# An embedding tower on one core: nine one-hot tables instead of ten, a third raw tile, and ids loaded four items at a time

### What does this kernel compute?

```python
e = jnp.stack([tbl_0[ids[:, 0]], ..., tbl_25[ids[:, 25]]], axis=1)      # (2048, 26, 128)
combined = jnp.concatenate([e, r_dense_x[:, None, :]], axis=1)          # (2048, 27, 128)
interact = jnp.einsum('bfd,bgd->bfg', combined, combined)
z = interact[:, _TRIU_I, _TRIU_J]                                       # (2048, 351)
h = jnp.concatenate([z, r_dense_x], axis=1)
h = jnp.maximum(h @ W_top1 + b_top1, 0.0)                               # 479 x 512
h = jnp.maximum(h @ W_top2 + b_top2, 0.0)                               # 512 x 256
y = h @ W_top3                                                          # 256 x 1
```

### What was edited?

Nine tables are multiplied with one-hot columns, and 17 are gathered; in the last block two of the nine are gathered too, so that 19 tables are gathered there as before. The gathered tables of most tiles fall into five groups instead of four. There are three raw tiles instead of two. The host lays the ids out item by item, so one load brings those of four items, and two such buffers replace the ring of four items. These loads, and those of the weights, are issued by SyncE when all but the last gather of a chosen burst have landed. Five matmuls at the start of TensorE's queue, whose result nothing reads, are gone.

```diff
--- before.py
+++ after.py
@@ -15,13 +15,12 @@
 SLOTS = 32
 QUAD = 4
 BANK = 512
-HOT = 10
+HOT = 9
 LATE = 0
 DIRECT = 5
-WARM = 5
-LEAVE = 3
+LEAVE = 2
 BOTH = max(LATE, LEAVE)
-RAW = 2
+RAW = 3
 DENSE = 2
 RING = 3
 PIECE = 4
@@ -35,7 +34,26 @@
 LOADS_AHEAD = 3
 LOADS_AT_ONCE = 2
 IDS = 4
-WEIGHTS_FROM = 3
+IDS_RING = 2
+IDS_FROM = 1.8
+WEIGHTS_FROM = 6
+
+
+def block_orders(nh):
+
+    first = list(range(BOTH, nh)) + list(range(LATE, BOTH)) + list(range(LATE))
+    direct = first[:2 * DIRECT:2]
+    return first, [j for j in first if j not in direct] + direct, direct
+
+
+def hot_items(nh, blocks):
+
+    first, split, _ = block_orders(nh)
+    items = []
+    for h in range(blocks):
+        skipped = LATE if h == 0 else LEAVE if h == blocks - 1 else 0
+        items += [(j, h) for j in (first if h == 0 else split) if j >= skipped]
+    return items
 
 
 def build(nc, dense_t, ids, hot_ids, tables, hot_tables, w1, b1, w2, b2, w3, out):
@@ -115,14 +133,8 @@
         return sum(len(turn_groups[u]) for u in range(t % RAW, t, RAW)) + g + 1
 
 
-    used = {j: range(1 if j < LATE else 0, blocks - 1 if j < LEAVE else blocks) for j in range(nh)}
-    hot_order = list(range(BOTH, nh)) + list(range(LATE, BOTH)) + list(range(LATE))
-
-
-    direct = hot_order[:2 * DIRECT:2]
-    split_order = [j for j in hot_order if j not in direct] + direct
-    items = [(j, h * tiles_block, tiles_block) for h in range(blocks) for j in (hot_order if h == 0 else split_order)
-             if h in used[j]]
+    hot_order, split_order, direct = block_orders(nh)
+    items = [(j, h * tiles_block, tiles_block) for j, h in hot_items(nh, blocks)]
     items_of = {j: [it for it, item in enumerate(items) if item[0] == j] for j in range(nh)}
     first_item = {j: items_of[j][1 if j in direct else 0] for j in range(nh)}
     round_no = {j: n for n, j in enumerate(hot_order)}
@@ -134,7 +146,7 @@
         pieces += [(it, cut[i], cut[i + 1]) for i in range(count)]
         item_end.append(len(pieces))
     item_start = [0] + item_end[:-1]
-    j_th = [n for h in range(blocks) for n in range(len([j for j in range(nh) if h in used[j]]))]
+    j_th = [it - min(i for i, item in enumerate(items) if item[1] == first) for it, (_, first, _) in enumerate(items)]
     last_item = [max(it for it, (_, first, n) in enumerate(items) if first <= t < first + n) for t in range(tiles)]
 
     def hot_pieces(t):
@@ -254,7 +266,7 @@
         hot_lo = sb("hot_lo", [P, chunk_at[nh], P], F32R)
         weights_lo = sb("weights_lo", [P, n_kz * d1 + m1 * d2], F32R)
         weights_hi = sb("weights_hi", [P, n_kz * d1 + m1 * d2], F32R)
-        ids_wide = sb("ids_wide", [P, IDS, BLOCK], I16)
+        ids_wide = sb("ids_wide", [P, IDS_RING, IDS, BLOCK], I16)
         row_sb = {n: sb(f"row_sb{n}", [P, n]) for n in row_kinds}
         onehot = sb("onehot", [P, RING, PIECE * BLOCK], F32R)
         gram = sb("gram", [P, feats - 1, groups_block])
@@ -277,6 +289,8 @@
 
         weight_parts = [[t[0:n, k, :] for t in (w1z_hi, w1z_lo, w1z_at)] for k, n in enumerate(kz)]
         weight_parts += [[t[:, k:k + 2, :] for t in (w2_hi, w2_lo, w2_at)] for k in range(0, m1, 2)]
+        ids_loads = hot_ids.shape[0] // IDS
+        per_item = nf * tiles_block / nh
         n_loads = 2 * n_kz + m1 + 2
         n_weights = n_loads + 3
         shared_from = (tiles - 1) * n_gram
@@ -291,7 +305,8 @@
         lead_in = [[sem(f"lead_in{k}_{g}") for g in range(most_turns)] for k in range(RAW)]
         last_in = [[sem(f"last_in{k}_{g}") for g in range(most_turns)] for k in range(RAW)]
         hot_landed = [[sem(f"hot_landed{j}_{k}") for k in range(2)] for j in range(nh)]
-        ids_wide_in = [sem(f"ids_wide_in{k}") for k in range(IDS)]
+        first_ids_in = sem("first_ids_in")
+        ids_wide_in = [sem(f"ids_wide_in{k}") for k in range(IDS_RING)]
         dense_in = [sem(f"dense_in{k}") for k in range(DENSE)]
         weights_in = sem("weights_in")
         weights_rounded = sem("weights_rounded")
@@ -353,6 +368,11 @@
         def reach(eng, which, value):
             if value > 0:
                 eng.wait_ge(which, value)
+
+        def burst_landed(eng, k):
+
+            for t, f in gathers[k * BURST:(k + 1) * BURST - 1]:
+                eng.wait_ge(lead_in[t % RAW][group_of[t, f]], landed(t, group_of[t, f], False, f))
 
         def gram_copy(eng, copy, done, quads, m):
             eng.wait_ge(gram_full, m + 1)
@@ -439,12 +459,21 @@
                 sp.dma_start(dense_sb[h % DENSE][:, :], dense_t[:, h * BLOCK:(h + 1) * BLOCK]).then_inc(
                     dense_in[h % DENSE], 16)
 
-            def ids_load(it):
-                j, first, n = items[it]
-                reach(sp, piece_ready, item_end[it - IDS] if it >= IDS else 0)
-                sp.dma_start(ids_wide[:, it % IDS, 0:n * P],
-                             hot_ids[j:j + 1, first * P:(first + n) * P].to_broadcast([P, n * P])).then_inc(
-                    ids_wide_in[it % IDS], 16)
+            def ids_load(n):
+
+                k = n % IDS_RING
+                reach(sp, piece_ready, item_end[(n - IDS_RING + 1) * IDS - 1] if n >= IDS_RING else 0)
+                if n == 0:
+                    sp.dma_start(ids_wide[:, 0, 0, :], hot_ids[0:1, :].to_broadcast([P, BLOCK])).then_inc(first_ids_in, 16)
+                    return
+                sp.dma_start(ids_wide[:, k, :, :].rearrange("p i n -> p (i n)"),
+                             hot_ids.rearrange("(g i) n -> g (i n)", i=IDS)[n:n + 1, :].to_broadcast([P, IDS * BLOCK])).then_inc(
+                    ids_wide_in[k], 16)
+
+            def first_ids_rest():
+                sp.dma_start(ids_wide[:, 0, 1:, :].rearrange("p i n -> p (i n)"),
+                             hot_ids.rearrange("(g i) n -> g (i n)", i=IDS)[0:1, BLOCK:].to_broadcast([P, (IDS - 1) * BLOCK])).then_inc(
+                    ids_wide_in[0], 16)
 
             def weights_load(k):
                 if k < 2 * n_kz:
@@ -476,24 +505,32 @@
                              hot_tables[j].rearrange("(p c) d -> p c d", p=P)[:, half, :]).then_inc(hot_landed[j][k], 16)
 
             sp.dma_start(ids_sb[:, :, :], ids).then_inc(ids_in, 16)
-            early = nh - LATE
-            for n in range(early):
+            ids_load(0)
+            for n in range(nh):
                 reach(sp, piece_ready, item_start[n - LOADS_AHEAD] if n > LOADS_AHEAD else 0)
-                ids_load(n)
-                for k in range(2):
-                    half_load(2 * n + k)
+                if n % IDS == IDS - 1:
+                    ids_load(n // IDS + 1)
+                half_load(2 * n)
+                if n == 0:
+                    first_ids_rest()
+                half_load(2 * n + 1)
                 if n == 2:
                     dense_load(0)
 
-            for it in range(early, len(items)):
-                ids_load(it)
-                if it == early + 2:
-                    dense_load(1)
-                n = it - early - WEIGHTS_FROM
-                if 0 <= n < n_loads // 2:
+
+            ids_at = {int((IDS * (n - IDS_FROM) * per_item) // BURST): n for n in range((nh + 1) // IDS + 1, ids_loads)}
+            weights_at_burst = [k for k in range(WEIGHTS_FROM, len(gathers) // BURST) if k not in ids_at][:n_loads // 2]
+            for k in range(max(ids_at) + 1):
+                if k in ids_at or k in weights_at_burst:
+                    burst_landed(sp, k)
+                if k in ids_at:
+                    ids_load(ids_at[k])
+                if k in weights_at_burst:
+                    n = weights_at_burst.index(k)
                     weights_load(2 * n)
-                    sp.wait_ge(piece_ready, item_end[it - IDS] + 1)
                     weights_load(2 * n + 1)
+                    if n == 1:
+                        dense_load(1)
             sp.wait_ge(y_stored, 16 * blocks)
 
         @block.gpsimd
@@ -511,10 +548,8 @@
                 if f == turn_groups[t][g][0] and t >= RAW:
                     freed = group_of[t - RAW, min(turn_groups[t][g][-1], gathered[t - RAW] - 1)]
                     pool.wait_ge(turn_full[k], turned(t - RAW, freed))
-                if n % BURST == 0:
-                    for lead in range(max(n - BURST, 0), n - 1):
-                        tl, fl = gathers[lead]
-                        pool.wait_ge(lead_in[tl % RAW][group_of[tl, fl]], landed(tl, group_of[tl, fl], False, fl))
+                if n % BURST == 0 and n > 0:
+                    burst_landed(pool, n // BURST - 1)
                 nc.gpsimd.indirect_dma_start(
                     out=raw[k][:, f, :], out_offset=None, in_=sources[f],
                     in_offset=bass.IndirectOffsetOnAxis(ap=ids_sb[:, t, f:f + 1], axis=0),
@@ -631,10 +666,6 @@
                     last.then_inc(tail_full[kind], 1)
 
             pe.wait_ge(ident_ready, 1)
-
-            for _ in range(WARM):
-                nc.tensor.matmul(tail_ps[0][:, 0:BLOCK], ident[:, :],
```

(13 more changed lines are left out.)

### What does the profiler show before the change?

One profiled execution on the slowest core, in us unless ns is written; L12 is line 12 of the kernel. 1 busy time (PEld: TensorE's weight loads), 2 busy tenths in 40 slices (PEclk: granted clock), 3 DMA queues, 4 the chain that ended last, 5 costly groups with the idle time before them and its releaser, 6 DMA issues.

```text
span 464.5 us, 8989 instructions
## 1 busy us (share of the span) xinstructions
PE 434.6 (94%) x3428; PEld 409.0 (88%) x3428; DVE 242.4 (52%) x279; ACT 280.7 (60%) x996; POOL 252.9 (54%) x270
## 2 busy tenths in 40 slices
PE   7878998879999899999999999998999999989897
PEld 5767898769999899999999898998999998978796
DVE  4868986641566336582466614773356723411152
ACT  3444554967466674677647674775747775877652
POOL 5554465666465656555556566655654565566300
PEclk9899999999999999999999999998999999999999
DMA  5773433121222122211222212221222212111100
GB/s 174 213 210 111 109 101 84 51 59 47 62 58 62 53 59 57 61 54 43 61 55 62 59 43 71 55 61 53 56 58 52 55 51 57 41 47 46 30 1 0
DMA packets 25770, 31.16 MB, mean 67 GB/s; under 512 B 6490, under 2 KB 18976, under 8 KB 25728
## 3 DMA queue, kind: packets, MB, share of 16 engines
q0 software_dynamic: 8384, 17.19, 14.0%
q1 hardware_dynamic: 16464, 12.62, 10.0%
q10 hardware_dynamic: 880, 0.80, 0.6%
HBM read 30.57 MB, written 0.01 MB: 66 GB/s over the span
## 4 chain that ended last, share of the span: by engine, by line
PE 81%; DMA 7%; ACT 6%; issue 4%; DVE 1%; SPq 0%; ACTq 0%; DVEq 0%
PE x_ps L554 30%; PE gram_ps L568 23%; PE tail_ps L622 14%; DMA hot_in<-in_tbl 7%; PE x_ps L535 5%; PE tail_ps L601 3%; ACT gram L366 2%; PE tail_ps L592 2%; PE tail_ps L628 1%; ACT xt L348 1%; ACT z L380 1%; DVE onehot L807 1%; PE x_ps L661 0%; ACT weights_hi L770 0%; PE tail_ps L672 0%
## 5 line engine op out<-in xcount | busy, mean ns | idle before, releaser
L518 POOL DMA_INDIRECT raw<-in_tbl,ids_sb x262 | 252.0, 962 | 182.5 <-issue 91.2
L807 DVE TENSOR_TENSOR onehot<-ids_wide,row_ps 128x1024 fp32r<-128x1024 int16 (+1 forms) x175 | 195.8, 1154 | 83.3 <-PE x_ps L554 65.3
L554 PE MATMUL x_ps<-onehot,hot_hi 128*128 128x256 f32 x616 | 162.8, 299 | 12.1 <-DVE onehot L807 7.0
L366 ACT COPY gram<-gram_ps 32x104 f32<-32x104 f32 x496 | 117.9, 238 | 68.0 <-PE gram_ps L568 49.4
L554 PE MATMUL x_ps<-onehot,hot_lo 128*128 128x256 f32 x616 | 153.4, 282 | 0.0
L568 PE MATMUL gram_ps<-xt 128*128 128x108 f32 x1024 | 133.1, 276 | 2.9 <-issue 1.6
L554 PEld LDWEIGHTS x_ps<-onehot,hot_hi 128*128 128x128 f32 x616 | 116.6, 189 | 18.9 <-issue 13.6
L568 PEld LDWEIGHTS gram_ps<-xt 128*128 128x128 f32 x1024 | 124.0, 192 | 5.4 <-issue 2.0
L554 PEld LDWEIGHTS x_ps<-onehot,hot_lo 128*128 128x128 f32 x616 | 117.1, 190 | 0.0
L348 ACT COPY xt<-x_ps 128x128 f32<-128x128 f32 (+1 forms) x104 | 47.8, 514 | 34.0 <-PE x_ps L554 30.2
L433 DVE TENSOR_TENSOR h_lo<-h,h_hi 128x256 fp32r<-128x256 f32 x28 | 12.0, 429 | 70.0 <-ACT h L405 54.3
(11 more groups left out here) (76 smaller groups left out, 325.7 us busy)
## 6 DMA issues: line engine op xcount, KB each, us to landing
ids_wide<-in_hot_ids SPq DMA_DIRECT2D x77, 64.0 KB
raw<-in_tbl,ids_sb POOLq DMA_INDIRECT x262
hot_in<-in_tbl SPq DMA_DIRECT2D x14, 256.0 KB, 3.2
hot_in<-in_tbl SPq DMA_DIRECT2D x6, 320.0 KB, 5.2
weights_in_place<-in_w SPq DMA_DIRECT2D x6, 128.0 KB
dense_sb<-in_dense_t ACTq DMA_DIRECT2D x6, 128.0 KB
dense_sb<-in_dense_t SPq DMA_DIRECT2D x2, 128.0 KB
w1d_sb<-in_w SPq DMA_DIRECT2D x2, 128.0 KB
```

The lines of the kernel that those rows point to most:

```text
L366: last = copy(gram[rows, :, per_fill * i:per_fill * (i + 1)], src)
L518: nc.gpsimd.indirect_dma_start(out=raw[k][:, f, :], out_offset=None, in_=sources[f], in_offset=bass.IndirectOffsetOnAxis(ap=ids_sb[:, t, f ...
L554: last = nc.tensor.matmul(ps, table[:, chunk_at[j] + c, :], moving[:, c - a, :], start=(c == 0 and table is tables_of[0]), stop=(c == chun ...
L807: nc.vector.tensor_tensor(columns(p), ids_wide[:, it % IDS, 0:width].unsqueeze(1).to_broadcast([P, n, width]), row_no[chunks[j]][:, a:b].u ...
```

### How fast was the old version?

| What | Before |
|---|---|
| Time, median of 3 (lowest to highest) | 466.16 us (463.84 to 466.62) |
| The profiled execution | 466.31 us, span 464.5 us |
| TensorE busy (granted clock 0.993 of full) | 434.6 us, 94% |
| ScalarE, GpSimd, VectorE busy | 280.7, 252.9, 242.4 us |
| HBM read | 30.57 MB |
| Loads of ids | 77 of 64 KB |
| Table loads, issue to landing | 14 of 256 KB, 3.2 us; 6 of 320 KB, 5.2 us |
| Gathers | 262, of 128 rows of 512 B |

### What happened to the run time?

New time over old: 1.0079, so slower.

The kernel after takes 469.11 us (median of 42 executions, 465.4 to 473.34) against 467.67 us (42 executions, 460.57 to 473.76). The ratio is 1.0079 with a 95% interval of 1.0055 to 1.0102: slower by 0.8%, where 457 us was forecast. The profiled execution took 471.29 us, with a span of 469.5 us. Ratios with their intervals, and median clocks, leave out executions more than 1.5% above the fastest of the same kernel, while medians of times are over all.

The account below looks back on a forecast made before the run. The prediction took GpSimd's chain of row gathers to set the end: 466 us + 21 for 14 new gathers - 29 of lost time regained = 458, less another microsecond of late transposes, so 457 us, range 447 to 469 us.

Parts of the forecast that it names:

- The gathers set the end: GpSimd's row gathers, growing from 262 to 276, were to set the end, with TensorE alone ending near 431 us.
- The sum itself: Whole kernel: 466 + 21 (14 new gathers) - 29 (lost time regained) = 458 us, less one for late transposes: 457 us.
- A pair of high and low products costs 0.513 us, 70 pairs 35.9 us: TensorE's one-hot products: removing a ten-chunk table from seven blocks was to save 70 pairs at 0.513 us, 35.9 us.
- What TensorE is spared shortens its chain: TensorE: 35.9 us of products removed and 2 us of transposes added were to let it alone end near 431 us.
- A third raw tile alone gives little: Gather buffers: no gather waits for a transpose to free a raw tile, so a third alone gives little.
- two thirds of the 43 us go: Gathers: of about 43 us lost to late landings and beside id loads, 29 us were to go.
- The way to the other side: Gathers: table and weight losses remain, id loads stall bursts, only about 12 us go: 475 us; slower by over 1%: 0.14.

### Why was the prediction wrong?

It forecast 457 us, by gathers that alone set the end and lose less time than before; measured were 469.11 us, a ratio of 1.0079, slower by 0.8%.

**The main cause.** Work taken from TensorE did not shorten TensorE's chain, which runs in step with ScalarE's copies, while the table that went over to the gathers lengthened the gathers' chain. The first part: leaving out 63 pairs of one-hot products, 15 us of issue time, from the kernel before gave 0.9987 (0.9938 to 1.0037) of its time, and the profile has no wait of TensorE for a gather there. In the profiles, half clock and waits, above all for ScalarE's copies, take the place of what TensorE is spared (table below). The second: the exchange of tables alone, with the old loads, takes 1.0167 (1.0124 to 1.0211), with the last gather at 453.4 us instead of 438.9 (the run with pairs left out, same chip) and TensorE waiting for its landing. With the new loads and the third raw tile as well, the whole change is at 1.0079 (1.0055 to 1.0102), and on the chip of the two runs just named at 1.0061 (0.9997 to 1.0126). In the profiles of the first comparison the last gather starts at 436.7 us, where the kernel before has 435.2, and the last transpose 6.8 us behind it instead of 3.4: it is not the gathers that are late. The time does not get below that of the kernel before, since TensorE's side had gained nothing. Why it gains nothing is known in part only (below).

**"The gathers set the end": wrong, and the step that failed.** The prediction gave TensorE's side 431 us and so saw 26 us of slack behind the gathers. With 13 of the gathers left out of the kernel after, the last one started at 428.4 us and the time stayed at 0.9981 (0.9897 to 1.0066) of the kernel before; the last transpose came 22.4 us after the last gather. The gathers bind only where the other side is not late.

**The sum itself** had a term mis-sized too: 29 us of lost time were to go from the gathers, and 19 went. That the last gather then starts some 10 us later than forecast (436.7 us against 435.2 + 21 - 29 = 427, and one less for late transposes) looks like nearly the whole miss of 12 us. It is not the explanation, for with the last gather at 428.4 us, in that run, the time was still that of the kernel before.

**"A pair of high and low products costs 0.513 us, 70 pairs 35.9 us": mis-sized by a factor of two.** The busy times of the high and the low products were added, but these two groups alternate and overlap in the pipeline. The timeline of the kernel before shows them 0.12 us apart:

```profile
201.55 0.28 PE L554 MATMUL x_ps<-onehot,hot_lo 128*128 128x256 f32 x1
201.67 0.28 PE L554 MATMUL x_ps<-onehot,hot_hi 128*128 128x256 f32 x1
201.79 0.28 PE L554 MATMUL x_ps<-onehot,hot_lo 128*128 128x256 f32 x1
201.91 0.28 PE L554 MATMUL x_ps<-onehot,hot_hi 128*128 128x256 f32 x1
202.03 0.28 PE L554 MATMUL x_ps<-onehot,hot_lo 128*128 128x256 f32 x1
```

A pair takes 0.24 us, so 70 pairs are 16.8 us. By the Trainium skill (TensorE: Matmul & The Clock Gate, "Wait — 56ns, not 53.3ns?") back-to-back matmuls start N / 2.4 GHz plus 2.5 ns apart, an estimate of 109 ns for 256 columns. The trace has 119 to 120 ns, each of these matmuls with weights of its own, and the measurement decides.

**"What TensorE is spared shortens its chain": wrong.** The table takes the starts of TensorE's matmuls from the traces. The pace of a matmul is the median time to the next start of those with its tiles and shape, over all ten profiles. Half of the time at half clock is put down to the clock, and the rest over the pace to waits. It counts from the first matmul whose result is used to the last matmul (us, one profiled execution each):

| | first to last | at its pace | half clock | waits |
|---|---|---|---|---|
| Kernel before | 455.9 | 411.8 | 3.4 | 40.6 |
| Kernel after | 460.4 | 396.6 | 13.7 | 50.1 |
| Before, 63 pairs left out (a second chip) | 464.2 | 396.8 | 13.7 | 53.8 |
| Before, exchange of tables alone (the same) | 475.3 | 396.6 | 18.8 | 59.9 |
| Before, with the new loads of ids and weights (a third chip) | 469.2 | 411.8 | 15.4 | 42.0 |
| Before, five groups of transposes (the same) | 472.3 | 411.8 | 5.1 | 55.3 |

The kernel after issues 15.2 us less than the kernel before, and has 10.3 us more of half clock and 9.5 us more of waits. The sum is 4.5 us more, and its first useful matmul starts 0.5 us later (6.8 us against 6.3, though the five matmuls ahead of it are gone): 5.0 us, the difference of the spans. The waits that the profile puts down to ScalarE's copies grow from 4.7 to 16.9 us, and the idle time before the transposes from 2.2 to 6.4 us. In this table the two executions with all of TensorE's one-hot products and four groups have 41 and 42 us of waits, the one with a fifth group 55, and those with 15 us less work 50 to 60.

These are single executions. How much of the half clock comes from the change they do not tell, for the run with the new loads has 15.4 us of it on ten tables. The median over executions says more: on the second chip the granted clock was 0.986 for the kernel before and 0.971 with the 63 pairs left out. An estimate from that: 0.015 of 475 us is at most 7.1 us of full-clock work, almost half of the 15 us.

Stretches of 13.7 us at half clock came where TensorE had been busy 1.35, 1.51 and 2.07 of 4 us; with 2.42 of 4 us, ahead of the products of the last but one tile in the kernel before, full clock followed. By the Trainium skill (TensorE: Matmul & The Clock Gate, "What's actually happening") the throttled clock is the default state and activity releases it. The trace agrees as far as these four places go. Four matmuls put ahead of those products in the kernel after gave no gain (1.0111, 1.0056 to 1.0167), but on a chip where the kernel after kept full clock there anyway, so that idle time is what brings the lower clock in each execution is argued, not shown.

**"A third raw tile alone gives little", "two thirds of the 43 us go": not separated.** 436.7 - 3.3 - 275 x 1.49 = 23.7 us are still lost, so 19 of the 43 us went, not 29. The new loads alone, on ten tables, left the last gather at 434.1 us (434.0 with the old loads and five groups of transposes, same chip); with nine tables, together with the raw tile, they moved it from 453.4 to 442.0 us. Which of the two did it was not tried.

**The fifth group of transposes**, which 17 gathered tables need, was left out of the prediction. In the kernel before, with nothing else changed, a fifth group gave 1.0107 (1.0006 to 1.0207); the kernel after without it was still at 1.0096 (1.0043 to 1.0148). It is a contributor at most.

**The way to the other side** named table and weight loads that stall bursts, so that only 12 of the 43 us go, to 475 us. The sign was right, and 19 us went, nearer to 12 than to 29. But it too let the gathers alone set the time, and by the run with 13 gathers less they did not.

What stays open is why ScalarE pauses with work at hand (the pauses released by "remote"), which hold TensorE's PSUM buffers, which part of the clock and of the waits comes from the change and which with the execution, and how the rest of the 15 us, beyond the clock, divides over single waits.

### What carries over to other kernels?

Groups of matmuls that alternate overlap: price one from start to start in the timeline, never by adding busy times. Before moving work from a full engine to another chain, shorten each chain by itself once: here 15 us less on TensorE and 13 gathers less each gave nothing, which says that neither is to be traded for the other at par. And TensorE at 94%, with many short waits for its neighbour, did not turn spared work into time here.

### What did the runs show of the hardware?

In one run ScalarE paused up to 2.8 us at a time where the profile names neither an engine nor a load of the kernel as what released it. Two rows of its waits, from the kernel before with 63 pairs left out (us in total, times, longest):

```profile
ACT xt L349 <- remote: 8.6, 6, 2.8
...
ACT z L381 <- remote: 4.9, 4, 1.8
```

Such rows together are 20.6 us in that execution, 5.9 us in the profile of the kernel before and 13.2 us in that of the kernel after.

The mean granted clock differed between executions of one kernel. Over all 23 executions of the kernel before on one chip, the two with 0.961 took 483.06 and 489.38 us, the one with 0.993 took 472.49 us, and the correlation of clock and time is -0.88; over all 23 on another chip it is -0.68. Among the shorter executions alone (14 and 11) it is only -0.62 and -0.17, so the clock is not all of the scatter, and the correlation does not tell which of the two brings the other. From 471.02 to 489.38 us this is a spread of 3.9%, on a core that works alone, and a single execution can't tell a change of the kernel from it.
